# A sequence tower on one core: embedding, first convolution and feed-forward taken in two halves of 64 sequences

## The chip, the core and the metric

The program runs on one NeuronCore of a Trainium2 chip. Five engines work from queues of their own and meet through semaphores: TensorE (PE in the profile, with its weight loads as PEld), VectorE (DVE), ScalarE (ACT), GpSimd (POOL) and SyncE (SP), which issues most of the DMA transfers. The metric is the device time of one execution in microseconds (us); the times of several runs are given by their median.

## What is computed

128 sequences of 200 token ids go through an embedding and two layers, each a convolution over the positions (a product in frequency space, per channel) and a feed-forward; all has 64 channels per token. Behind that stand an attention, two expert stages and a state-space stage, which the change doesn't touch.

```
x = item_emb[input_ids] + pos_emb[None, :, :]
x = _ln(x, ln0_w, ln0_b)
for l in range(L):
    f = jnp.fft.rfft(x, axis=1, norm='ortho')
    w = (cw[l, :, :, 0] + 1j * cw[l, :, :, 1])[None]
    y = jnp.fft.irfft(f * w, n=seq_len, axis=1, norm='ortho')
    x = _ln(y + x, fln_w[l], fln_b[l])
    h = gelu(einsum('bsh,hf->bsf', x, d1_w[l]) + d1_b[l])
    h = einsum('bsf,fh->bsh', h, d2_w[l]) + d2_b[l]
    x = _ln(h + x, iln_w[l], iln_b[l])
```

## The kernel before

The positions of a sequence are held as 100 pairs, an even and an odd one. The array `region`, seen as `G.bp`, has the pair on its partition (100 rows, and a row of ones for a constant term), and on a row 128 features (two positions of 64 channels) by 128 sequences.

**Embedding** (`phase_embed`). GpSimd gathers rows of the table by their ids, 200 gathers of 128 rows (line 526). One gather has one position of all 128 sequences, sequences on partitions; eight make a tile. For each of 25 tiles TensorE turns the rows (line 574), VectorE adds the positions (line 646), two matmuls and ScalarE make the normalisation, VectorE applies it (line 653), ScalarE scales (line 596), and SyncE writes four rows of 64 KB into `region` (line 507), one for each pair of positions. So `region` is whole only with the last gather, since each gather holds all the sequences. Between tiles 3 and 9 TensorE and VectorE also make the lag kernels of both convolutions, the folded weights and the state-space matrices.

**Convolution** (`phase_conv`, a block of its own per layer). A channel's convolution is a product with a Toeplitz matrix. A step has 4 channels: SyncE loads their lagged copies from DRAM into one of two slots of `toep` (line 668), and TensorE makes, for each channel, each of the two output parities from each of the two input parities, 4 products of 128 columns (all sequences) with 4 weight loads (line 708). Each float32 product is two instructions. VectorE and ScalarE each copy half of a step out (lines 726 and 733). SyncE asks for the kernels of step t when step t-2 is done.

**Feed-forward** (`phase_ffn`). 32 tiles of 4 sequences, in a software pipeline written out by hand. VectorE takes the statistics of a tile (line 891, eight instructions), finds the reciprocal root with a guess and three Newton turns of small instructions, each of which waits for the one before (lines 901 to 925), and scales the rows (line 931). TensorE turns them (line 803), ScalarE copies (line 854), TensorE multiplies up (line 790), ScalarE applies the gelu (line 846), TensorE multiplies down with the kept input (lines 815 and 829), ScalarE copies (line 867), TensorE turns back (line 810), ScalarE squares (line 858), VectorE sums the squares (line 905) in the same Newton turns as a later tile, and writes the tile to `region` (line 949). In layer 0 VectorE's step t takes the statistics of tile t, scales tile t-1 and ends tile t-6. Four banks of PSUM, `pf`, hold the product up.

A block ends when all its engines have ended their part; only then does the next one start.

Of the kernel before, what the change touches and what calls it, by code (L numbers as in the profile page):

```python
# [5 lines left out]
F32 = mybir.dt.float32  # L6
# [28 lines left out]
CH = 4  # L35
ROOT = float(HID) ** 0.5
HALF_BITS = 1597463007.0

# [395 lines left out]

def phase_embed(nc, G):
# [3 lines left out]
    D, NT = G.dram, PAIR_TILES  # L439
    TILE_TOKENS = 2 * PAIR_TILE  # L440
    SLOTS = 4
    PREP = 3
    with ExitStack() as ctx:
# [3 lines left out]
        L = Norm(ctx, nc, sem, "e", PCOLS, 1e-12)  # L447
        ids = sb("e_ids", [NB, SEQ], I32)
        rows = sb("e_rows", [NB, SLOTS, TILE_TOKENS * HID])
        z = sb("e_z", [128, PCOLS])  # L450
        y = sb("e_y", [128, PCOLS])
        x0 = sb("e_x0", [128, 2, PCOLS])
        pos = sb("e_pos", [128, NJ])
# [7 lines left out]
        gain, rise = sb("e_gain", [HID, 1]), sb("e_rise", [HID, SEQ + 1])  # L461
        pz, pk0, pk1 = pt("e_pz"), pt("e_pk0"), pt("e_pk1")
        pk = [pk0, pk1]
        ids_here, loads = sem("ids_here"), sem("loads")
        rows_here = [sem(f"rows_here{i}") for i in range(SLOTS)]
        first_loads = sem("first_loads")
        z_turned, z_ready, x0_ready = sem("z_turned"), sem("z_ready"), sem("x0_ready")
        stored = [sem("stored0"), sem("stored1")]
        lag_copied, weighted, scaled = sem("lag_copied"), sem("weighted"), sem("scaled")
        prep_made, prep_copied, prep_out = sem("prep_made"), sem("prep_copied"), sem("prep_out")  # L470
        pairs = [(ids, D["ids"])]
        first_weights = [(G.ident, D["ident"]), (pos, D["pos"]), (G.center_m, D["center_m"]), (G.mean_m, D["mean_m"]),
                         (G.vec, D["vec"])]
        weights = [(G.flip, D["flip"]), (cw, D["cw"]), (dft, D["dft"]),
                   (d2t, D["d2t"]), (d2b, D["d2b"]), (d1, D["d1"]), (G.gelu_b, D["gelu_b"])]
# [4 lines left out]
        cleared, region_top = sem("cleared"), G.region[96:128, :]  # L480

        with nc.Block() as block:
            @block.sync
            def _(sp):
                for dst, src in pairs:
                    sp.dma_start(dst[:], src).then_inc(ids_here, 16)
                for dst, src in first_weights:
                    sp.dma_start(dst[:], src).then_inc(first_loads, 16)
# [7 lines left out]
                def kernels():  # L496
                    sp.wait_ge(prep_copied, 3)
                    for l in range(LAYERS):
                        sp.dma_start(G.lag_dram[l], lag[:, l, :]).then_inc(prep_out, 16)
                    sp.dma_start(G.rise_dram, rise[:]).then_inc(prep_out, 16)  # L500
                sp.wait_ge(cleared, 1)

                def step(t, k):
                    sp.wait_ge(x0_ready, t + 1)
                    for q in range(PAIR_TILE):
                        pair = q * NT + t
                        sp.dma_start(G.bp[pair:pair + 1, :, :], x0[:, k, q * NB:(q + 1) * NB]).then_inc(stored[k], 16)
                for t in range(NT):
                    step(t, t % 2)
                    if t == PREP + 2:  # L510
                        kernels()
                    if t == PREP + 4:
                        sp.wait_ge(prep_out, 16 * (LAYERS + 1))
                        for early in range(2):
                            load_toeplitz(sp, G, 0, early)
# [16 lines left out]
            def _(pe):  # L532
# [31 lines left out]
                def step(t, k):  # L564
                    m = t
                    if t == PREP:
                        lags()
                    if t == PREP + 1:
                        folds()
# [1371 lines left out]
```

## Time and profile before

| | us |
|---|---|
| median of 3 runs | 1655.79 (1655.44 to 1660.02) |
| the profiled execution | 1661.63 |
| its span, first to last instruction | 1659.7 |
| mean granted clock of TensorE | 0.894 of full speed |

| stage in the span | from | to |
|---|---|---|
| embedding, kernels and folded weights | 0 | 278.7 |
| convolution 0 | 278.7 | 343.0 |
| feed-forward 0 | 343.0 | 507.6 |
| convolution 1 | 508.9 | 573.0 |
| feed-forward 1 | 573.0 | 765 |
| the rest | 765 | 1659.7 |

In the page's 40 slices the first seven tell most: GpSimd is busy through six of them, TensorE is granted half of its clock there, and only then does the convolution begin. TensorE is busy 1407.3 us of the span, VectorE 912.9 us. A busy time is not a limit by itself: an engine that waits between dependent instructions can be full with gaps in it.

### The profile page before, as it was taken

The page shows a single profiled execution, that of the slowest core. Times are in us where ns is not written, and L with a number is a line of the kernel's source. Part 1 is how long each engine was busy: PE and PEld are TensorE (multiplying, and loading weights), DVE is VectorE, ACT ScalarE, POOL GpSimd, SP SyncE. Part 2 cuts the span into 40 slices and gives each one's busy share as a digit, 9 for nine tenths or more (in the row PEclk, how much of TensorE's full clock was granted, in tenths as well). Part 3 has the DMA queues.
Part 4 walks back from the last instruction along what each step waited for, and adds up shares of the span by engine and source line. Part 5 has one row for each costly group of instructions (what it writes and reads, how often), then busy time and mean ns, then how long its engine had stood idle before and what let it go on. Part 6 is the DMA issues. An engine that isn't in the chain of part 4 may idle for free. (4 is left out here: it accounts for less than half of the span.)

```text
span 1659.7 us, 28433 instructions
## 1 busy us (share of the span) xinstructions
PE 1407.3 (85%) x9260; PEld 745.6 (45%) x9260; DVE 912.9 (55%) x2818; ACT 846.3 (51%) x1413; POOL 352.8 (21%) x354
## 2 busy tenths in 40 slices
PE   2745545989997899995899886999889989999998
PEld 1311113944447744442555554444366634343343
DVE  4231111179993388875677773444356646666665
ACT  1233221147771177775787774777544424444443
POOL 7777770000000000002000004444265400000000
PEclk9755555989998999997999997999989979999999
DMA  5789993210001200002000000111100000000000
GB/s 78 47 74 55 53 54 31 87 30 2 1 1 49 62 1 2 1 1 80 1 2 2 2 2 23 48 48 48 39 0 0 0 1 20 26 20 26 20 25 28
DMA packets 61341, 45.16 MB, mean 27 GB/s; under 512 B 10042, under 2 KB 54211, under 8 KB 61112
## 3 DMA queue, kind: packets, MB, share of 16 engines
q1 hardware_dynamic: 54840, 37.25, 12.7%
q0 software_dynamic: 6400, 6.57, 5.8%
q8 instruction: 63, 1.03, 0.3%
q14 instruction: 38, 0.31, 0.1%
HBM read 21.96 MB, written 6.81 MB: 17 GB/s over the span
## 5 line engine op out<-in xcount | busy, mean ns | idle before, releaser
L526 POOL DMA_INDIRECT e_rows<-in_item_emb_dram,e_ids x200 | 189.0, 945 | 63.3 <-issue 60.0
L846 ACT ACTIVATE f_g<-f_pf,gelu_b 128x400 f32<-128x400 f32 x256 | 131.6, 595 | 22.1 <-PE f_pf L790 22.1
L708 PE MATMUL c_po<-region,toep 100*100 (+3 forms) x1024 | 122.3, 281 | 16.0 <-PEq L95 6.7
L1651 ACT ACTIVATE x_hm<-x_pf,x_b 128x512 f32<-128x512 f32 x100 | 68.7, 687 | 120.1 <-PE x_pf L1577 119.5
L708 PEld LDWEIGHTS c_po<-region,toep 100*100 100x100 f32 (+1 forms) x1024 | 118.8, 177 | 19.6 <-issue 19.5
L1705 DVE TENSOR_SCALAR x_hm<-x_pf,x_b 128x512 f32<-128x512 f32 x100 | 75.1, 751 | 75.2 <-PE x_pf L1577 70.2
L1003 POOL TENSOR_TENSOR a_wbase<-a_wbase,ident 128x128 f32<-128x128 f32 x2 | 1.2, 613 | 520.9 <-DMA a_wbase<-in_r_base_dram 520.9
L891 DVE BATCH_NORM_STATS2 f_stats<-conv_out 100x6 f32<-100x64 f32 x512 | 108.6, 220 | 0.0
L790 PE MATMUL f_pf<-f_z,d1c 64*64 64x400 f32 x1024 | 106.2, 532 | 2.7 <-ACT f_z L854 2.7
L653 DVE TENSOR_TENSOR e_y<-e_centered,e_rstd 128x512 f32<-128x512 f32 x25 | 17.3, 692 | 153.1 <-ACT e_rstd L167 153.1
L1577 PE MATMUL x_pf<-x_xn,x_w1c 64*128 64x512 f32 x400 | 101.2, 625 | 0.0
L829 PE MATMUL f_pv<-f_g,d2c 128*64 128x400 f32 x512 | 100.1, 512 | 0.0
L1584 PE MATMUL x_po<-x_hm,x_w 128*64 128x512 f32 x400 | 95.6, 599 | 0.1
L580 PE MATMUL e_centered<-e_z,center_m 128*128 128x512 f32 x50 | 50.4, 1110 | 43.1 <-DVE e_z L646 43.1
L733 ACT ACTIVATE conv_out<-c_po 100x512 f32 (+1 forms) x32 | 19.7, 615 | 123.0 <-PE c_po L708 123.0
L726 DVE COPY conv_out<-c_po 100x512 f32 (+1 forms) x32 | 22.2, 693 | 107.9 <-PE c_po L708 107.9
L574 PE MATMUL e_pz<-ident,e_rows 128*128 128x128 f32 x100 | 26.9, 424 | 63.9 <-DMA e_rows<-in_item_emb_dram,e_ids 63.9
L153 ACT ACTIVATE e_square<-e_centered 128x512 f32<-128x512 f32 x25 | 14.9, 597 | 123.1 <-PE e_centered L580 123.1
L867 ACT ACTIVATE f_c<-f_pv,d2bc 128x400 f32<-128x400 f32 x64 | 38.0, 594 | 54.9 <-PE f_pv L829 54.9
L146 PE MATMUL e_variance<-e_square,mean_m 128*128 128x512 f32 x50 | 50.9, 1121 | 17.2 <-ACT e_square L153 17.2
L1196 DVE TENSOR_TENSOR a_probs<-a_ps,a_mask 100x300 f32<-100x300 f32 x128 | 54.0, 464 | 19.5 <-PE a_ps L1069 18.9
L1381 DVE TENSOR_TENSOR r_xn<-r_centered,r_rstd 128x400 f32<-128x400 f32 x32 | 18.4, 575 | 83.7 <-ACT r_rstd L167 83.7
(255 smaller groups left out, 3082.9 us busy)
## 6 DMA issues: line engine op xcount, KB each, us to landing
toep<-lag_kernels SPq DMA_DIRECT2D x32, 314.1 KB
region<-e_x SPq DMA_DIRECT2D x100, 64.0 KB, 7.3
out_dram<-x_outs SPq DMA_DIRECT2D x25, 256.0 KB, 2.0
r_wa<-expert_w SPq DMA_DIRECT2D x64, 64.5 KB, 1.9
r_wb<-expert_w SPq DMA_DIRECT2D x64, 64.5 KB, 1.8
e_rows<-in_item_emb_dram,e_ids POOLq DMA_INDIRECT x200, 7.4
expert_w<-in_r_w_dram SPq DMA_DIRECT2D x1, 2193.0 KB, 7.7
e_dft<-in_dft_dram SPq DMA_DIRECT2D x1, 315.6 KB
```

What stands on the lines that cost most here:

```text
L146: pe.matmul(L.variance[:, 0:L.cols], G.mean_m[:], L.squares[slot][:, :], start=True, stop=True).then_inc(L.variance_ready, 1)
L526: pool.indirect_dma_start(rows[:, t % SLOTS, q * HID:(q + 1) * HID], None, D["item_emb"], bass.IndirectOffsetOnAxis(ap=ids[:, token:token ...
L708: mm = pe.matmul(po[k][bank][0:NJ, (2 * po_par + ch) * NB:(2 * po_par + ch + 1) * NB], toep[0:rows, k, 2 * bank + ch, a:a + SEQ - 1:2], G. ...
L790: mm = pe.matmul(pf[2 * ck + par][quad(side), 0:COLS], G.d1c[quad(par), layer, ck * 128 + side * HID:ck * 128 + (side + 1) * HID], z[quad( ...
L829: mm = pe.matmul(pv[quad(par), 0:COLS], G.d2c[:, layer, ck, :], g[:, k, 2 * ck + par, :], start=False, stop=(ck == 1), skip_group_check=True)
L846: act.activation(g[:, n % 2, 2 * ck + par, :], pf[2 * ck + par][:, 0:COLS], ACT.Gelu, bias=G.gelu_b[:, layer, ck:ck + 1]).then_inc(gelu_do ...
L891: dve.bn_stats(stats[:, n % 2, q, :], G.y_flat[:, first:first + HID]).then_inc(stats_ready, 1)
L1196: dve.tensor_tensor(probs[:, q % 2, side, :], ps[0:NJ, side, 0:3 * NJ], mask[:], ALU.mult).then_inc(probs_ready, 1)
L1577: pe.matmul(pf[par][ck % 2][:, :], w1c[quad(par), ck * 128:(ck + 1) * 128], xn[quad(par), k, :], start=False, stop=True).then_inc(up_made, 1)
L1584: mm = pe.matmul(po[par * HID:(par + 1) * HID, :], w2[:, ck, :], hm[:, par, ck, :], start=False, stop=(ck == FCH - 1), skip_group_check=True)
L1651: act.activation(hm[:, 0, ck, :], pf[0][ck % 2][:, :], ACT.Relu, bias=b1[:, ck:ck + 1]).then_inc(relu0, 1)
L1705: dve.tensor_scalar(hm[:, 1, ck, :], pf[1][ck % 2][:, :], b1[:, ck:ck + 1], 0.0, ALU.add, ALU.max).then_inc(relu1, 1)
```

## The change

**Rows and order.** The ids are laid out on the host in another order: 8 groups of 16 sequences, 25 gathers of 128 rows in each. In a gather the partition of the first 100 rows is the pair of positions, one sequence and parity to a gather. A group has 32 such blocks of 100 rows: 25 come with the gathers, and the 7 others lie in the 28 upper rows of the 25 gathers. Seven DMAs per group move them to partitions 0 to 99 (`Rows.move`). The number of gathers stays 200. No turning on TensorE and no write of rows into `region` by DMA is left.

**Normalising.** For every 8 sequences (a pair of tiles) VectorE adds the positions, takes 16 statistics and makes a reciprocal root and a shift with small dependent instructions (`normalise`), and ScalarE writes 16 pieces of 100 x 64 into `region` (`apply`). The scale and shift of this first normalisation go into the lag kernels and into a `rise` row, as layer 1 had it before.

**Two halves.** The first block gathers, normalises and applies 64 sequences; GpSimd goes 10 gathers further there. Then one block holds convolution 0 and feed-forward 0: TensorE convolves the first half, takes feed-forward steps 0 to 14, convolves the second half, and takes the other steps. GpSimd gathers the other 90 times there. Pairs 8 and 9 are normalised within the first half's convolution, pairs 10 to 15 between VectorE's feed-forward steps 1 to 15. Layer 0 loads its lag kernels twice, 32 times in all instead of 16.

**Three kernel blocks.** The two products with the same kernel (even from even, odd from odd) become one with both parities as its columns, in both layers: three weight loads per channel instead of four, over as many columns. `toep` has three slots, and the loops of the convolution are written out.

```diff
+    def gather(self, pool, G, first, last):
+        for i in range(first, last):
+            group, q = i // MAIN, i % MAIN
+            slot = group % ROW_SLOTS
+            if q == 0:
+                at_least(pool, self.applied, BLOCKS * (group - ROW_SLOTS + 1))
+            pool.indirect_dma_start(self.rows[:, slot, q * HID:(q + 1) * HID], None, G.dram["item_emb"],
...
+    def move(self, sp, group):
+        slot, use = group % ROW_SLOTS, group // ROW_SLOTS + 1
+        sp.wait_ge(self.early_here[slot], 16 * GATHERS * use)
+        sp.wait_ge(self.late_here[slot], 16 * (MAIN - GATHERS) * use)
+        for q in range(MOVED):
+            src = self.rows[NJ + 4 * q:NJ + 4 * q + 4, slot, 0:MAIN * HID].rearrange("r (g h) -> r g h", h=HID)
+            sp.dma_start(self.rows[0:NJ, slot, (MAIN + q) * HID:(MAIN + q + 1) * HID], src).then_inc(self.moved[slot], 16)
...
+        for ch in range(CH):
+            row = CH * t + ch
+            pe.matmul(bank[:, :, ch, :], kernels(ch, 1, NJ + 1), G.bp[:, row:row + HID + 1:HID, b:b + n], start=True,
+                      stop=False, skip_group_check=True)
+            for par in range(2):
+                mm = pe.matmul(bank[:, par, ch, :], kernels(ch, 2 - 2 * par, NJ), G.bp[0:NJ, (1 - par) * HID + row, b:b + n],
+                               start=False, stop=True, skip_group_check=True)
...
+                    for load in range(TOEP_SLOTS, 2 * CONV_STEPS):
+                        sp.wait_ge(C.made, load + 1 - TOEP_SLOTS)
+                        load_toeplitz(sp, G, layer, load)
+                        if load == CONV_STEPS - 4:
+                            R.move(sp, SUPERS // 2)
...
+                    for t in range(CONV_STEPS):
+                        C.tensor_step(pe, G, t, 0)
+                    for s in range(SECOND_HALF):
+                        step(s, s % 2)
+                    pe.wait_ge(R.applied, 2 * HALF_PAIRS * GATHERS)
+                    pe.wait_ge(gelu_done, 4 * SECOND_HALF)
+                    for t in range(CONV_STEPS):
+                        C.tensor_step(pe, G, t, 1)
...
+                    for t in range(0, CONV_STEPS, 2):
+                        C.vector_step(dve, G, t, 0)
+                        if t == 4:
+                            R.normalise(dve, HALF_PAIRS)
+                        if t == 12:
+                            R.normalise(dve, HALF_PAIRS + 1)
+                    pair = HALF_PAIRS + 2
+                    for t in range(SECOND_HALF + 1):
+                        step(t, t % 2)
+                        if t in NORMAL_AFTER:
+                            R.normalise(dve, pair)
+                            pair += 1
```

VectorE's queue in feed-forward 0 before, from the end of step 1 (`f_scaled` is the tile for TensorE, line 931) into step 2:

```order
L924 TENSOR_TENSOR f_trial<-f_trial,f_total 100x16
L925 SCALAR_TENSOR_TENSOR f_guess<-f_trial,f_guess 100x16
L931 TENSOR_TENSOR f_scaled<-conv_out,f_guess 100x512
L901 TENSOR_TENSOR f_diff<-f_stats 100x8
L902 TENSOR_TENSOR f_spread<-f_stats 100x8
```

And the same place after, where `t_rows` are gathered rows and `t_stats` their statistics:

```order
L1053 SCALAR_TENSOR_TENSOR f_guess<-f_trial,f_guess 100x16
L1059 TENSOR_TENSOR f_scaled<-conv_out,f_guess 100x512
L515 TENSOR_TENSOR t_rows<-t_rows,t_pos 100x1024
L519 BN_STATS t_stats<-t_rows 100x6 x16
L522 TENSOR_TENSOR t_mean<-t_stats 100x16
L523 TENSOR_TENSOR t_spread<-t_stats 100x16
L524 TENSOR_TENSOR t_diff<-t_stats 100x16
L525 SCALAR_TENSOR_TENSOR t_total<-t_diff 100x16
```

The whole of `normalise` (lines 515 to 536) stands between two steps of the feed-forward; six such pieces do.

SyncE's queue in the first half's convolution after, around the move of group 4:

```order
L694 DMA toep<-lag_kernels 100x4x201
L695 DMA toep<-rise 1x4x201
L495 DMA t_rows<-t_rows 100x1x64 x7
L694 DMA toep<-lag_kernels 100x4x201
L695 DMA toep<-rise 1x4x201
```

Before, one load followed another there; now the seven moves, and the wait for their gathers, stand ahead of the kernels of step 13.

## Rows read from the trace of the kernel before

**Rows 1.** Work by stretch: engines' busy us (instructions), granted clock, DMA share, GB/s.

```profile
0.00:278.70 278.70, 141.20 (x243) 52.82 (x244) 66.14 (x139) 70.55 (x107) 189.20 (x204) 0.61 0.78 57
278.70:343.00 64.30, 61.06 (x512) 59.44 (x512) 11.08 (x16) 9.83 (x16) 0.00 (x0) 0.95 0.24 70
343.00:508.90 165.90, 151.74 (x1088) 66.32 (x1088) 153.15 (x857) 114.65 (x225) 0.00 (x0) 0.94 0.02 5
508.90:573.00 64.10, 61.22 (x512) 59.30 (x512) 11.08 (x16) 9.84 (x16) 0.00 (x0) 0.96 0.24 71
```

**Rows 2.** The gather's line: duration ns min/median/max, first and last start; landing.

```profile
L526 POOL DMA_INDIRECT e_rows<-in_item_emb_dram,e_ids x200: 940/944/1112, 3.1 to 251.8; - x100
...
DMA to landing us min/median/max: 2.4/7.4/11.9
```

**Rows 3.** Timeline of VectorE in feed-forward 0: statistics, then one steady step.

```profile
343.24 0.97 DVE L891 BATCH_NORM_STATS2 f_stats<-conv_out 100x6 f32<-100x64 f32 x7
...
404.79 0.17 DVE L901 TENSOR_TENSOR f_diff<-f_stats 100x8 f32<-100x8 f32 x1
...
409.40 0.16 DVE L901 TENSOR_TENSOR f_diff<-f_stats 100x8 f32<-100x8 f32 x1
```

**Rows 4.** Timeline of VectorE, 504 to 506 us: dependent instructions with nothing between them.

```profile
504.80 0.17 DVE L915 TENSOR_SCALAR f_guess<-f_total 100x16 int32<-100x16 int32 x1
505.01 0.17 DVE L920 SCALAR_TENSOR_TENSOR f_trial<-f_guess 100x16 f32<-100x16 f32 x1
```

**Rows 5.** Timeline, SyncE's issue of four row writes: start us, us.

```profile
27.68 2.48 SPq L507 DMA_DIRECT2D region<-e_x  x4
```

**Rows 6.** SyncE's waits, 255 to 285 us: us in total, times, longest.

```profile
SPq L482 <- DMA region<-e_x: 6.5, 1, 6.5
```

**Rows 7.** Groups by form up to 770 us, VectorE: busy us, mean ns.

```profile
L931 DVE TENSOR_TENSOR f_scaled<-conv_out,f_guess 100x512 f32<-100x512 f32 x64 | 44.3, 692 | 2.4 <-DVE f_guess L925 0.3
```

**Rows 8.** Groups by form, ScalarE: busy us, mean ns.

```profile
L596 ACT ACTIVATE e_x<-e_y,vec 128x512 f32<-128x512 f32 x25 | 20.3, 813 | 19.0 <-DVE e_y L653 19.0
...
L324 ACT ACTIVATE m_prep<-m_lam 128x65 f32<-128x65 f32 x1 | 0.2, 241 | 0.0
```

**Rows 9.** Timeline of feed-forward 0: four gelus; VectorE in step 16; the last write.

```profile
401.95 2.05 ACT L846 ACTIVATE f_g<-f_pf,gelu_b 128x400 f32<-128x400 f32 x4 [0.26 <-PE f_pf L790]
...
412.79 0.69 DVE L931 TENSOR_TENSOR f_scaled<-conv_out,f_guess 100x512 f32<-100x512 f32 x1
...
506.89 0.69 DVE L949 TENSOR_TENSOR region<-f_pback,f_guess 100x512 f32<-100x512 f32 x1
```

**Rows 10.** Timeline of convolution 0, TensorE: its first two groups of instructions.

```profile
278.71 10.44 PE L708 MATMUL c_po<-region,toep 100*100 100x128 f32 x64 [5.93 <-PEq L482]
...
289.56 7.23 PE L708 MATMUL c_po<-region,toep 100*100 x64 [0.41 <-DMA toep<-lag_kernels]
```

**Rows 11.** Chain of waits: eight instructions of 64 columns at full clock.

```profile
1371.60 1.03 PE x_plog L1599 x8
```

**Rows 12.** Weight loads by form: count, busy us, mean ns of one.

```profile
L708 PEld LDWEIGHTS c_po<-region,toep 100*100 100x100 f32 x768 | 96.6, 177 | 9.2 <-issue 9.2
...
L1599 PEld LDWEIGHTS x_plog<-x_rwc,x_xn 128*128 128x128 f32 x200 | 25.6, 200 | 22.6 <-issue 18.9 <-DVE x_xn L1741 3.6
```

**Rows 13.** Work by stretch: start of convolution 0; two kernel loads in flight.

```profile
278.70:285.30 6.60, 6.59 (x31) 6.60 (x32) 0.69 (x1) 0.00 (x0) 0.00 (x0) 0.50 0.00 0
...
346.00:347.00 1.00, 0.00 (x0) 0.00 (x0) 0.93 (x8) 0.00 (x0) 0.00 (x0) 0.50 0.70 189
```

**Rows 14.** The page's DMA queues: packets, MB, share of 16 engines' span.

```profile
q0 software_dynamic: 6400, 6.57, 5.8%
```

**Rows 15.** Timeline of GpSimd, 95 to 125 us: two gathers.

```profile
103.16 0.95 POOL L526 DMA_INDIRECT e_rows<-in_item_emb_dram,e_ids  x1 [0.30 <-issue]
104.41 1.00 POOL L526 DMA_INDIRECT e_rows<-in_item_emb_dram,e_ids  x1 [0.30 <-issue]
```

**Rows 16.** Timeline of VectorE beside them: instructions with two inputs in SBUF.

```profile
102.43 0.75 DVE L354 TENSOR_TENSOR m_prep<-m_prep 128x65 f32<-128x65 f32 x4
```

More of the change, by code:

```diff
@@ L583, in _ @@
-                run_unrolled(pe, NT, 0, step)
+                pe.wait_ge(loads, 16 * len(weights))
+                for l in range(LAYERS):
+                    for c in range(2):
+                        mm = pe.matmul(pk[l][0:HID, 0:NLAG], cw[:, l, c, :], dft[:, c, :],
+                                       start=(c == 0), stop=(c == 1))
+                    mm.then_inc(prep_made, 1)
+                pe.wait_ge(lag_copied, 2)
+                pe.wait_ge(prep_copied, 2)
+                pe.wait_ge(weighted, 1)
@@ new lines, in _, with load_toeplitz @@
+                for pair in range(HALF_PAIRS):
+                    R.normalise(dve, pair)
+                    for part in work.get(pair, ()):
+                        part()
+def load_toeplitz(sp, G, layer, load):
+    t, slot = load % CONV_STEPS, load % TOEP_SLOTS
+    src = bass.AP(G.lag_dram.tensor, G.lag_dram[layer].offset + t * (CH * NLAG), [[2, NJ], [NLAG, CH], [1, SEQ + 1]])
+    sp.dma_start(G.toep[0:NJ, slot, :, :], src).then_inc(G.toep_here[layer][slot], 16)
+    sp.dma_start(G.toep[NJ:NJ + 1, slot, :, :], G.rise_dram[t * CH:(t + 1) * CH, layer, :].unsqueeze(0)
+                 ).then_inc(G.toep_here[layer][slot], 16)
@@ L775, in phase_ffn, with _ @@
         out_turned, out_ready = sem("out_turned"), sem("out_ready")
-        grouped = lambda a: a.rearrange("p (g c) -> p g c", c=HID)
+        front = not last
+        R, C = G.rows, Conv(nc, G, layer, sem, pf, NB // 2) if front else None
         with nc.Block() as block:
-            if not last:
+            if front:
                 @block.sync
                 def _(sp):
-                    for early in range(2):
+                    for load in range(TOEP_SLOTS, 2 * CONV_STEPS):
[3 more added lines that the diff above has]
+                            R.move(sp, SUPERS // 2)
+                        if load == CONV_STEPS + TOEP_SLOTS - 1:
+                            for group in range(SUPERS // 2 + 1, SUPERS):
+                                R.move(sp, group)
+                    sp.wait_ge(C.made, 2 * CONV_STEPS)
+                    for early in range(TOEP_SLOTS):
                         load_toeplitz(sp, G, 1, early)
+                @block.gpsimd
+                def _(pool):
+                    R.gather(pool, G, FIRST_GATHERS + AHEAD, SUPERS * MAIN)
             @block.tensor
@@ L836, in step @@
                         up(s, 1)
-                run_unrolled(pe, NT, 5 if last else 3, step)
+                if front:
+                    for t in range(CONV_STEPS):
[6 more added lines that the diff above has]
+                        C.tensor_step(pe, G, t, 1)
+                    for s in range(SECOND_HALF, NT + 3):
+                        step(s, s % 2)
+                else:
+                    run_unrolled(pe, NT, 5, step)
             @block.scalar
```

417 lines of the change are left out of this document (237 added, 180 removed).

## The prediction

> **What bounds the kernel now.** I read the work by stretch first [rows 1], since a mean over the kernel hides that its stages have different limits. Up to 278.7 us GpSimd works 189 us and nothing else is near full: this stage is 200 gathers at 1.25 us each, from 3.1 to 251.8 us [rows 2], and a tail. In the two convolutions TensorE is busy 61 of 64 us. In feed-forward 0 VectorE is busy 153 of 166 us and TensorE 152. Which of the two sets the end there shows only in VectorE's order in time: a steady step begins at 404.79 and the next at 409.40 us, 4.61 us [rows 3], and it is a chain of instructions that wait for one another, 0.21 us from start to start [rows 4], with no gap in it that another engine ends. So VectorE has no room: what is put into its queue there is added to the end.
>
> **What the change removes.** The convolution must no longer wait for gather 200 but for gather 100, which starts at 3.1 + 99 x 1.25 = 126.9 us. It lands after 2.4 to 7.4 us [rows 2]; I take 5. Then the seven moves. The trace has no transfer within SBUF; the nearest rows are the last four row writes of the stage, 512 packets, 2.5 us for the issue [rows 5] and 6.5 us more until they were there [rows 6], so 9 us; seven moves are 700 smaller packets. The low end is 4 us (issue, and the quickest landing [rows 2]); the high end 15 (9 x 700/512 is 12.3, and gathers run beside it). Then `normalise`: the added positions are 1024 columns, where 512 take 0.69 us [rows 7] and 16 take 0.17 [rows 4], so 1.2; 16 statistics at 0.14 each [rows 3], 2.3; 14 dependent small instructions at 0.21, 2.9, and two more, 0.2; in all 6.6 us. Then `apply`, 16 pieces of 64 columns: one alone takes 0.24 us (line 324) [rows 8], four in a row overlap (2.05 us for 400 columns each, 0.51 instead of some 0.6) [rows 9], and a scale and a bias add up to 0.2 (line 596) [rows 8]; 0.22 each, 3.5 us, between 2.6 and 5.3. With 1 us for the change of block the convolution starts at 126.9 + 5 + 9 + 6.6 + 3.5 + 1 = 152.0 us instead of 278.7. The turning, the old normalising and the 100 row writes go too, but they lay beside the gathers and give nothing of their own.
>
> **What it adds: the first half's convolution.** Of the step's 24 instructions 8 have 128 columns and 16 have 64. The first cost 7.23/64, less the pipeline's end, 0.11 us [rows 10]. For 64 columns the product alone would be 0.056 us, but each loads weights first. Eight instructions of 64 columns with 128 columns of weights took 1.03 us, 0.129 each [rows 11], at the full clock, and such a load is recorded at 200 ns against 177 for the 100 columns here [rows 12]. So the load sets the pace: 0.129 x 100/128 = 0.10 us. A step is 8 x 0.11 + 16 x 0.10 = 2.48 us; the bounds are 1.78 (no load shows) and 2.64. TensorE starts at half clock (0.50 up to 285.3 us [rows 13]), and the first 64 instructions then took 10.44 us against 7.23 [rows 10]: 3.2 us more. While two kernel loads are in flight the DMA share is 0.70 at 189 GB/s [rows 13], so 314 KB hold their engines 1.66 us, while the gathers take 38% of them (5.8% of the span for 200 [rows 14], 0.48 us of each 1.25). 1.66/0.62 = 2.7 us a step in this half. SyncE's queue then matters: the moves of group 4 stand behind load 12, that is at 3.2 + 10 x 2.7 = 30.2, land at 39.2, and load 13 behind them 3.9 later (one load fills a step of 3.5 us and a wait of 0.4 [rows 10]), at 43.1. Three steps and a copy of 0.6 more: 51.8 us. VectorE's pair 9 ends at 45.8 and is hidden. Feed-forward starts at 203.8 us.
>
> **Feed-forward, first part.** VectorE's steps 0 to 15 took 66.3 us before (343.1 to 409.4 [rows 3]). Six `normalise` are queued between them; behind each stand the next tile's statistics and scaling, for which TensorE and then ScalarE wait. 6 x 6.6 = 39.6 us, all on the path, 105.9 in all: 309.7 us. TensorE will idle in each piece and lose its clock, 3.2 us each time as above, but these fall into the 6.6 us that VectorE takes; if that cover failed, five times 3.2, 16 us. `apply` lies beside VectorE's next step, except the last, on which TensorE waits: 3.5, 313.2 us. The gathers are done by then: 90 x 1.25 from 152.5 give 265, with landing, moves, `normalise` and `apply` 289. They have 24 us to spare.
>
> **Second half and rest.** The convolution, now without gathers, 16 x 2.48 + 3.2 = 42.9. Then a copy of 0.7, VectorE's step 16 up to the scaled tile, 3.4 (409.40 to 412.79), from there the old course to the last write, 94.8 (412.79 to 507.6) [rows 3, 9], and 1 for TensorE's clock: 456.0 us. Before it was 507.6, so 51.6 are saved, of 126.7 that the start had gained. Convolution 1 has the same columns and fewer loads, 8 instructions of 256 at 0.22 and 16 of 128 at 0.11, 3.5 us a step; with 3.2 for the clock and 0.6 for the copy it is 60.3 where the stretch took 64.1 [rows 1], and some 0.3 of that is the boundary: 3.5 saved, since the third slot takes the wait for the loads away. Nothing behind it changes. The profiled execution took 1661.6 us, 1661.6 - 55.1 = 1606.5; the median is 5.8 lower, and I take the same 55.1 off it: **1601 us**.
>
> **Two rules weighed.** A load from 100 partitions shows a share of 0.70 and not more with two in flight [rows 13]. The Trainium skill, DMA: Bandwidth & Descriptors, section on why a DMA increments its semaphore by 16, says that a transfer is spread over the largest number of engines up to 16 that divides the slowest dimension of both sides; for 100 partitions that is ten, and with the row for the constant on one more the trace agrees. By it the moves, from 4 partitions to 100, run on four engines: that is the rival of slow moves below.
>
> GpSimd's gathers kept their 1.25 us (103.16 to 104.41; one lasted 1.00 instead of 0.94) [rows 15] while VectorE ran instructions with two inputs in SBUF [rows 16]. The Trainium skill, SBUF — State Buffer, section "Who interferes with whom", says that an instruction of VectorE with two inputs in SBUF contends with one of GpSimd that reads SBUF, and one of them blocks. By that rule the gathers of the second half slow down; the trace doesn't agree so far.
>
> **The rivals.** (1) *VectorE's two-input work slows the gathers, and the whole becomes slower.* Second-half gathers at p us set the second convolution's start at 176.6 + 90 p; that binds from p = 1.52, and eats the whole gain at 2.13. At twice the pace, 2.5, it is 401.6, 88 more: 1689. For it: VectorE will be full beside the gathers, as it was not before. Against it [rows 15, 16]. (2) *Weight loads hide*: the second half's convolution takes 1.78 a step, 11 less; the first is held by DMA anyhow: 1590. Against it [rows 11, 12]. (3) *Slow moves*: 15 us instead of 9, once ahead of the start and once ahead of load 13, 12 together: 1613. For it: few partitions on the one side, more packets than the row writes. (4) *The normalising fits into VectorE's queue*, and the gathers are the limit, at 289 instead of 313: 1577. Against it [rows 3, 4]: no free time. (5) *The three blocks do nothing*: 3.5 lost, 1605, inside the forecast's own range.
>
> **How the numbers follow.** My sum, with its own range of 1588 to 1612 (landing and `apply` at their ends), (5) included: 0.61. Weight loads hide 0.12, slow moves 0.14, normalising hidden 0.07, slow gathers 0.06. The range takes in (2), (3) with the uncovered clock, and (4): 1575 to 1626. A difference of 0.3%, 5 us, is about what a measurement of this kernel can tell from none. Faster by more: 0.92, from all cases but slow gathers and some of their milder form; within it 0.02; slower 0.06.
>
> **What would show it.** The convolution's first instruction near 152 us; 51 to 52 us until the feed-forward's first statistics; VectorE without gaps up to 310 us, six pieces of 6.6 us among its steps; a gather each 1.25 us up to 265; convolution steps of 2.5 us in the second half and 3.5 in layer 1; the last write of layer 0 near 456 us. A gather slower than 1.5 us, moves much longer than 9, or gaps in VectorE's queue would make it wrong.

## The result, and the profile after

The changed kernel takes 1649.68 us (median, 1646.71 to 1655.71), the kernel before 1658.18 on the same chip: a ratio of 0.9953, 95% interval 0.9943 to 0.9962. It is faster by 8.5 us, where 55.1 were forecast, and 1649.68 lies outside the range of 1575 to 1626. Five of the twenty executions show a mean granted clock of 0.93 and the others one of 0.87, at like times; the trace kept is one of the latter.

By the profiled executions (span 1659.7 before, 1647.0 after) the stages went like this:

| step of the prediction | forecast us | measured us |
|---|---|---|
| first convolution starts at | 152.0 | 153.0 |
| first half's convolution, up to the first statistics | 51.8 | 70.9 |
| feed-forward up to the last write of the second half | 109.4 | 110.3 |
| second half's convolution | 42.9 | 70.3 |
| from there to the last write of layer 0 | 99.9 | 96.6 |
| last write of layer 0 ends | 456.0 | 501.2 |
| convolution 1 | 60.3 | 59.6 |

Two rows miss, by 19.1 and 27.4 us, and both are half convolutions. The work by stretch shows why (columns as in [rows 1], whose stretches these answer to): embedding, first half, feed-forward, second half, feed-forward, convolution 1.

```profile
0.00:153.00 153.00, 14.32 (x43) 9.62 (x44) 83.16 (x357) 46.99 (x134) 107.67 (x114) 0.61 0.23 49
153.00:223.50 70.50, 70.21 (x384) 70.02 (x384) 17.68 (x76) 15.36 (x40) 53.12 (x56) 0.50 0.43 98
223.50:334.00 110.50, 75.57 (x478) 32.20 (x478) 97.93 (x571) 83.51 (x198) 34.85 (x35) 0.81 0.10 19
334.00:404.60 70.60, 70.23 (x384) 70.05 (x384) 6.46 (x12) 4.46 (x8) 0.00 (x0) 0.50 0.21 61
404.60:501.20 96.60, 85.98 (x610) 38.16 (x610) 90.35 (x478) 63.51 (x125) 0.00 (x0) 0.96 0.04 11
502.70:562.30 59.60, 58.15 (x384) 51.51 (x384) 11.07 (x16) 9.79 (x16) 0.00 (x0) 0.96 0.25 72
```

The column to read is the granted clock, the third from the right. In both half convolutions it is 0.50 from end to end, 1.2 GHz, while TensorE is busy 70.2 of 70.5 us and its weight loads as long. Before, the convolution over all sequences had 0.95 [rows 1], and 0.50 only for its first 6.6 us [rows 13].

The timeline of TensorE at the start of the first half's convolution (start us, us, line; 2 instructions are one float32 product), then two of VectorE's copies:

```profile
153.00 0.72 PE L721 MATMUL f_pf<-region,toep 101*100 101x128 f32 x2 [60.55 <-PEq L580]
153.51 0.81 PE L724 MATMUL f_pf<-region,toep 100*100 100x64 f32 x4
154.12 0.69 PE L721 MATMUL f_pf<-region,toep 101*100 101x128 f32 x2
...
157.65 0.69 DVE L738 COPY conv_out<-f_pf 100x512 f32<-100x512 f32 x1 [4.50 <-PE f_pf L724]
166.39 0.69 DVE L738 COPY conv_out<-f_pf 100x512 f32<-100x512 f32 x1 [8.06 <-PE f_pf L724]
```

A channel, six instructions, takes 1.10 us, and VectorE copies every second step, so a step is 8.74/2 = 4.37 us instead of the forecast 2.48. No instruction waits: there is no idle time in brackets after the first row.

The rest of the sum held, up to a few us. The gather's line against [rows 2], SyncE's moves, VectorE's first instruction behind them, and ScalarE's writes:

```profile
L484 POOL DMA_INDIRECT t_rows<-in_item_emb_dram,t_ids x200: 939/944/1915, 3.0 to 267.8; - x100
...
DMA to landing us min/median/max: 2.4/2.7/4.8
```

```profile
131.82 4.90 SPq L495 DMA_DIRECT2D t_rows<-t_rows  x7
...
139.12 1.23 DVE L515 TENSOR_TENSOR t_rows<-t_rows,t_pos 100x1024 f32<-100x1024 f32 x1 [11.77 <-DMA t_rows<-t_rows]
...
145.78 5.46 ACT L546 ACTIVATE region<-t_rows,t_shift,t_guess 100x64 f32<-100x64 f32 x16 [12.93 <-DVE t_shift L536]
```

The moves take 7.3 us from issue to use (9 forecast), the normalising 145.78 - 139.12 = 6.66 (6.6), the writes 5.46 (3.5, stated bound 5.3).

### The profile page after: what moved, and what is told of

It is laid out like the page before. It is cut to its first block and busy times, and to the rows that moved or that the text cites. A ratio compares the mean times of both kernels' runs of the same rounds, so it can differ in the third digit from the quotient of the medians.

```text
span 1647.0 us, 28305 instructions
## 1 busy us (share of the span) xinstructions
PE 1366.5 (83%) x9188; PEld 781.0 (47%) x9188; DVE 977.1 (59%) x3300; ACT 864.5 (52%) x1568; POOL 358.7 (22%) x354
## 5 line engine op out<-in xcount | busy, mean ns | idle before, releaser
L484 POOL DMA_INDIRECT t_rows<-in_item_emb_dram,t_ids x200 | 195.4, 977 | 72.8 <-issue 59.7
L721 PE MATMUL f_pf<-region,toep 101*100 101x128 f32 x256 | 89.0, 452 | 67.4 <-PEq L580 60.5
L546 ACT ACTIVATE region<-t_rows,t_shift,t_guess 100x64 f32<-100x64 f32 x256 | 87.4, 485 | 73.8 <-DVE t_shift L536 73.8
L724 PEld LDWEIGHTS f_pf<-region,toep 100*100 100x100 f32 x512 | 107.2, 288 | 0.0
L724 PE MATMUL f_pf<-region,toep 100*100 100x64 f32 x512 | 104.2, 359 | 0.0
L721 PEld LDWEIGHTS f_pf<-region,toep 101*100 101x100 f32 x256 | 57.7, 284 | 68.2 <-issue 60.7
L738 DVE COPY conv_out<-f_pf 100x512 f32<-100x512 f32 x16 | 11.1, 692 | 115.3 <-PE f_pf L724 115.3
L744 ACT ACTIVATE conv_out<-f_pf 100x512 f32<-100x512 f32 x16 | 9.6, 597 | 118.5 <-PE f_pf L724 118.5
L893 PE MATMUL f_pz<-flip,f_scaled 100*128 100x100 f32 x256 | 38.1, 275 | 36.4 <-DVE f_scaled L1059 36.4
L880 PEld LDWEIGHTS f_pf<-f_z,d1c 64*64 64x64 f32 x1024 | 33.8, 136 | 67.5 <-issue 62.2
```

The lines of the kernel that those rows point to most:

```text
L484: pool.indirect_dma_start(self.rows[:, slot, q * HID:(q + 1) * HID], None, G.dram["item_emb"], bass.IndirectOffsetOnAxis(ap=self.ids[:, i: ...
L546: act.activation(G.bp[0:NJ, par * HID:(par + 1) * HID, b], self.rows[0:NJ, slot, cols + g * HID:cols + (g + 1) * HID], ACT.Identity, bias= ...
L721: pe.matmul(bank[:, :, ch, :], kernels(ch, 1, NJ + 1), G.bp[:, row:row + HID + 1:HID, b:b + n], start=True, stop=False, skip_group_check=True)
L724: mm = pe.matmul(bank[:, par, ch, :], kernels(ch, 2 - 2 * par, NJ), G.bp[0:NJ, (1 - par) * HID + row, b:b + n], start=False, stop=True, sk ...
L880: mm = pe.matmul(pf[2 * ck + par][quad(side), 0:COLS], G.d1c[quad(par), layer, ck * 128 + side * HID:ck * 128 + (side + 1) * HID], z[quad( ...
```

## Experiments: what holds the clock down

Four explanations were open: the convolution's mix of products keeps the clock low (A), it stays low because TensorE comes to it from idling (C), its weight loads have this pace at any clock (D), or transfers pace it (B).

**Wide products ahead of each half.** The result of `wide` is not used.

```diff
+                def wide(count):
+                    for _ in range(count):
+                        pe.matmul(pz[:, :].rearrange("p (g c) -> p g c", c=128), G.center_r[:],
+                                  G.center_r[:].unsqueeze(1).to_broadcast([128, 4, 128]), start=True, stop=True,
...
+                    wide(20)
                     for t in range(CONV_STEPS):
                         C.tensor_step(pe, G, t, 0)
...
                     pe.wait_ge(gelu_done, 4 * SECOND_HALF)
+                    wide(20)
```

> Twenty wide products (512 columns, one pass, result unused) stand ahead of each half's convolution, so that TensorE comes to it from busy work and not from idling. What it tells apart is why the granted clock stayed at 0.50 through both halves' convolutions (16 steps of 4.37 us each). Theory A, the mix of the convolution itself holds the clock low: the clock is up at the first steps and falls back to 0.50 within the convolution; most steps stay at 4.37 us, the 20 products cost some 6 to 8.5 us each time (0.43 us each at half clock, less once it rises), a few quick steps give back 2 to 6 each: 1655 to 1664 us against 1649.7 for the changed kernel. Theory C, the cold start alone kept it low: the clock stays at 1.00, a step is 2.4 to 2.7 us, each half takes 39 to 43 us instead of 70, and the whole is 2 x (27 to 31 - 8) less, 1604 to 1612. Theory D, the weight loads have this pace at any clock: granted clock up, steps 4.37 all the same, 1664.

1613.53 us, ratio to the kernel before 0.9722 (0.9678 to 0.9765). Work by stretch in the first half:

```profile
156.00:159.00 3.00, 3.00 (x9) 2.32 (x8) 0.00 (x0) 0.00 (x0) 2.39 (x3) 0.56 0.15 33
...
165.00:168.00 3.00, 3.00 (x32) 3.00 (x32) 0.00 (x0) 0.60 (x1) 2.21 (x3) 1.00 0.62 178
...
200.00:205.00 5.00, 5.00 (x30) 5.00 (x29) 0.18 (x2) 3.99 (x12) 3.78 (x5) 0.50 0.36 93
```

And TensorE's timeline: the wide products, a channel soon after them, and the channel behind a wait.

```profile
153.78 7.08 PE L930 MATMUL f_pz<-center_r 128*128 128x512 f32 x20 [61.71 <-PEq L580]
161.25 0.42 PE L721 MATMUL f_pf<-region,toep 101*100 101x128 f32 x2
161.51 0.50 PE L724 MATMUL f_pf<-region,toep 100*100 100x64 f32 x4
161.85 0.42 PE L721 MATMUL f_pf<-region,toep 101*100 101x128 f32 x2
...
196.34 0.75 PE L721 MATMUL f_pf<-region,toep 101*100 101x128 f32 x2 [3.69 <-DMA toep<-rise]
196.88 0.81 PE L724 MATMUL f_pf<-region,toep 100*100 100x64 f32 x4
197.49 0.69 PE L721 MATMUL f_pf<-region,toep 101*100 101x128 f32 x2
```

With the clock raised to 2.4 GHz a channel takes 0.60 us, a step 2.4: the forecast pace. D falls. The convolution's own mix, which had not raised the clock in 70 us, keeps it for over 30, so A in its plain form falls too, and C stands. Then the step that the prediction had priced came out: SyncE's moves stand ahead of load 13, TensorE waits 3.69 us for it, and behind the wait the clock is 0.50 again and a channel takes 1.1 us to the end of the half. The second half had no such wait and held 1.00 throughout.

**No reloads.** The lag kernels of layer 0 are loaded for its first three steps only; the other 29 of its 32 loads are left out, so the output is not the reference's.

```diff
-                        load_toeplitz(sp, G, layer, load)
...
-        pe.wait_ge(self.toep_here[slot], 32 * (load // TOEP_SLOTS + 1))
+        pe.wait_ge(self.toep_here[slot], 32)
```

> The lag kernels of layer 0 are loaded for steps 0 to 2 only, and every step reads these three slots: 29 of 32 loads are left out, with their 15 MB of transfers. Theory B (the transfers, or the waits for them, pace the convolution): the step falls from 4.37 to 2.5 us and each half from 70 to 43, 1596 in all. Theories A, C and D: the step stays at 4.37 us at a granted clock of 0.50, and the whole within 2 us of 1649.7.

1650.24 us, ratio 0.9960 (0.9939 to 0.9981), as the changed kernel. The two half convolutions:

```profile
153.00:223.00 70.00, 69.12 (x380) 68.93 (x379) 17.71 (x76) 15.70 (x40) 53.15 (x56) 0.50 0.13 30
334.00:404.00 70.00, 70.00 (x384) 69.82 (x384) 6.46 (x12) 4.18 (x7) 0.00 (x0) 0.50 0.00 1
```

In the second half there is no transfer at all left (0.00 in the column before the last), and its 384 instructions take the same 70 us. B falls.

**Wide products within the convolution**, one per channel, and one per step:

```diff
         for ch in range(CH):
             row = CH * t + ch
+            if ch % 1 == 0:
+                self.wide(pe, G)
```

(`ch % 4` in the second run.)

> One wide product (512 columns, one pass, result unused) stands ahead of each of the four channels of a step, in both halves of convolution 0. Theory A (the mix holds the clock low, wider products in it raise it): granted clock near 1.00 after the first steps; a step is 2.48 us and four times 0.21 to 0.30, 3.3 to 3.7 us instead of 4.37, so each half takes 55 to 62 us instead of 70 and the whole 16 to 30 us less than 1649.7: 1620 to 1634. If the mix still holds it low: 4.37 and 4 x 0.45, 6.2 us a step, 58 more, 1708. Theory D (the loads' pace at any clock): clock up, 5.2 us a step, 27 more, 1677. Theory B (DMA traffic sets the step): wide products hide beside the loads' wait, 4.37, no change.

> One such wide product per step of four channels, a quarter of the run beside it. Theory A: it depends on how much the mix lacks. If this is enough, the clock rises, a step is 2.48 and 0.25, 2.7 us, each half 45 us and the whole 1600; if not, the clock stays at 0.50, a step is 4.37 and 0.45, 4.8 us, and the whole 1664. Theory D: 4.6 us a step, 1657. Theory B: no change, 1650.

1710.13 (1.0317, 1.0275 to 1.0360) and 1667.44 us (1.0058, 1.0040 to 1.0077): slower by 60 and 18 us than the changed kernel, about what the added work costs at half clock. The first run's first half:

```profile
153.00:251.00 98.00, 97.85 (x436) 88.92 (x437) 17.56 (x76) 15.11 (x39) 64.17 (x68) 0.50 0.29 75
```

The first case expected of it, a clock near 1.00 and 1620 to 1634 us, missed. The same wide products that raise the clock in a row of 20 don't raise it scattered among the others, at four to a step.

**Narrow products ahead.** With the moves spread as in the next run, 24 float32 products of 128 columns replace the 20 wide ones, the shape of convolution 0 before:

```diff
-                        pe.matmul(pz[:, :].rearrange("p (g c) -> p g c", c=128), G.center_r[:],
...
+                        pe.matmul(pz[0:NJ, 0:128], G.center_m[0:NJ, 0:NJ], G.center_m[0:NJ, :], start=True, stop=True,
```

> As the run with wide products ahead and the moves spread (1610.2 us), with 24 float32 products of 128 columns (100 x 100 weights, 48 instructions, the shape of convolution 0 before) in place of the 20 wide ones, result unused. If products of that shape raise the clock, as they did in convolution 0 before (after 6.6 us, 32 instructions): 6.6 us and 16 x 0.113, 8.4 us ahead of each half instead of 7.1, then 2.39 us a step; 1613 us. If they don't: 48 x 0.206, 9.9 us, and both halves at 4.37 us a step: 1666 us.

1611.73 us (0.9704, 0.9687 to 0.9720).

```profile
158.00:160.00 2.00, 2.00 (x12) 2.00 (x11) 0.00 (x0) 0.00 (x0) 1.68 (x2) 0.50 0.18 33
160.00:162.00 2.00, 2.00 (x18) 2.00 (x18) 0.00 (x0) 0.00 (x0) 1.39 (x3) 0.90 0.13 25
162.00:198.00 36.00, 35.28 (x352) 34.87 (x350) 13.34 (x53) 9.36 (x23) 27.46 (x29) 1.00 0.63 149
```

They start at 153.66, and the clock rises near 160.4 (1.00 for four fifths of the second stretch), 6.7 us later, as in [rows 13]. So the row that the forecast took its 3.2 us from holds for products of 128 columns, each behind a weight load; it doesn't hold for the half's mix, two thirds of whose instructions have 64. That was the error. Both A and C have a part: a half that starts at 0.50 stays there, since its mix doesn't raise the clock, and one that starts at 1.00 keeps it as long as no wait falls in. Which feature of the mix matters, its columns or its share of weight loads, no run separates.

**Moves spread.** As with 20 wide products ahead, and SyncE issues two moves behind each of loads 9 to 12.

```diff
-                        if load == CONV_STEPS - 4:
-                            R.move(sp, SUPERS // 2)
+                        if 9 <= load < 13:
+                            R.move(sp, SUPERS // 2, range(2 * load - 18, min(2 * load - 16, MOVED)))
```

> As the run with twenty wide products ahead of each half, and SyncE issues the seven moves of group 4 two at a time behind loads 9 to 12 instead of all behind load 12. In that run TensorE then waited 3.69 us for load 13, and from there on its clock was 0.50 and a step 4.37 us instead of 2.38. Theory A2 (idling is what loses the clock): no wait over 1 us, granted clock 1.00 to the end of the first half, 16 steps of 2.39 us, its end at 199 to 200 us instead of 209.5, and 1603.5 us against 1613.5. Rival B2 (the convolution's own mix loses the clock after some time, and the wait only fell together with it): steps go to 4.37 near the same place, 1610 to 1613. Rival B3 (the moves' traffic delays the loads wherever they stand): waits of 0.5 to 2 us at several steps, 1607 to 1613.

1610.16 us (0.9714, 0.9694 to 0.9734). First half's convolution:

```profile
160.70:199.40 38.70, 37.92 (x377) 37.50 (x377) 16.45 (x71) 9.36 (x23) 29.40 (x31) 1.00 0.61 153
```

The longest wait for a load is now 0.4 us, the clock holds to the end, and TensorE ends at 199.4 as expected. So the wait lost the clock, not time spent on the mix (B2) nor the moves' traffic (B3). But the whole gained 3.4 us and not 10: pair 9's normalising now ends at 199.7, ScalarE writes it ahead of its last copy, and feed-forward starts at 205.84. The gain went into the next wait.

## Experiments: what each part brings

**Not halved.** All sequences are gathered and normalised in the first block, convolution 0 and feed-forward 0 are as in layer 1.

```diff
-            phase_embed(nc, G)
-            phase_ffn(nc, G, 0)
+            phase_embed(nc, G)
+            phase_conv(nc, G, 0)
+            phase_ffn(nc, G, 0)
```

> Halving undone: all 200 gathers, moves, normalisings and writes in the first block, then convolution 0 over all 128 sequences (three kernel blocks, a block of its own), then feed-forward 0 without normalising in it. If the halves' slow steps have eaten what the early start gained: last gather at 252, 26 us from a last gather to the convolution as in the changed kernel, 278; convolution as layer 1's, 60, 338; feed-forward 0 as before, 164: 502 to 503 where the changed kernel ends layer 0 at 501.2, so 1649 to 1653 us. If the halving brought something even so (it then has to be hidden in another stage): 1656 us or more. The clock should rise in this convolution as in layer 1 (0.50 for some 5 us, then 1.00).

1653.33 us, ratio 0.9976 (0.9963 to 0.9988). The convolution over all sequences, at the start and after:

```profile
283.50:288.70 5.20, 5.18 (x18) 4.38 (x19) 0.69 (x1) 0.00 (x0) 0.00 (x0) 0.50 0.00 0
288.70:343.50 54.80, 53.62 (x368) 47.61 (x366) 10.39 (x15) 9.82 (x16) 0.00 (x0) 1.00 0.26 78
```

The clock rises there after 5.2 us, and 60 us do for the whole convolution, where two halves take 141. The halved kernel is only 3.6 us quicker (1649.68): of the 130.5 us by which its convolution starts earlier (153.0 against 283.5), 81 go back in the convolution, 39 in six normalisings on VectorE's path (6 x 6.5) and 5.5 in the writes ahead of the second half. That leaves 5; in the two traces layer 0 ends at 501.2 and 506.8.

**Four kernel blocks**, in both layers, in the halved kernel:

```diff
-            pe.matmul(bank[:, :, ch, :], kernels(ch, 1, NJ + 1), G.bp[:, row:row + HID + 1:HID, b:b + n], start=True,
...
+            for par in range(2):
+                pe.matmul(bank[:, par, ch, :], kernels(ch, 1, NJ + 1), G.bp[:, par * HID + row, b:b + n], start=True,
```

> Three kernel blocks undone: the product with the shared kernel is made once for each parity, four weight loads and 32 instructions to a step, over as many columns, in both layers; halves, gathers and slots as changed. The loads set the pace in the halves: 32 instructions at 0.170 us (half clock) are 5.44 us a step instead of 4.37, 17 more in each half, and 3 to 4 in convolution 1, 37 in all: 1687 us. If three blocks do nothing: 1650. If the clock rises with this mix: 32 at 0.093, 3.0 us a step, 1606.

1684.98 us, ratio 1.0171 (1.0151 to 1.0192); 35.3 more than the changed kernel, 37 were expected.

The first half by stretch, and TensorE's timeline in it:

```profile
153.00:240.00 87.00, 85.16 (x511) 85.19 (x512) 17.68 (x76) 15.18 (x40) 64.07 (x68) 0.50 0.33 84
```

```profile
161.20 0.54 PE L724 MATMUL f_pf<-region,toep 100*100 100x64 f32 x2
161.53 0.54 PE L722 MATMUL f_pf<-region,toep 101*100 101x64 f32 x2
```

Two instructions of 64 columns start every 0.33 us, 0.167 each at half clock, and TensorE works 85.2 us where three blocks take 70.2 over the same columns. The saved weight loads are worth 15 us in each half; the clock stays at 0.50 with this mix too. In convolution 1, at full clock behind its start, they are worth little: from its first product to its last copy it takes 59.3 us with four blocks and 58.2 with three, 1.1 less where 3 to 4 were expected.

## Experiments: a version that uses it

**Wide products where TensorE waits anyway.** 14 in the first block behind its last normalising, 14 ahead of the second half's last write, 24 behind feed-forward 0.

```diff
+                    pe.wait_ge(R.normal_ready, 2 * HALF_PAIRS)
+                    wide(14)
                     pe.wait_ge(R.applied, 2 * HALF_PAIRS * GATHERS)
```

> The wide products stand where TensorE waits anyway: 14 in the first block once the last normalising of the first half is made (ScalarE then writes for 5.5 us more), 14 between the last normalising of the second half and its last write, and 24 behind the last step of feed-forward 0, while VectorE ends it. Moves spread as in the run beside it. If a pause of 1 to 2 us between the wide products and the convolution keeps the clock: 7 and 7.5 us less than with the products on the path, and some 3 us less in convolution 1, which needs no start at half clock: 1603.5 - 17.5 = 1586 us. If such a pause loses it: both halves at 4.37 us a step, as in the changed kernel, 1646 to 1650.

1623.71 us in the median, but its eight runs lie anywhere from 1604.51 to 1649.87, so no one ratio describes it. One execution, of 1636.68 us, shows both outcomes:

```profile
140.00:147.00 7.00, 0.00 (x0) 0.00 (x0) 4.82 (x26) 0.00 (x0) 5.22 (x5) 1.00 0.13 28
156.00:183.00 27.00, 24.26 (x240) 23.93 (x239) 9.39 (x38) 8.16 (x21) 20.50 (x21) 0.99 0.55 124
188.00:212.00 24.00, 22.92 (x126) 22.73 (x125) 8.45 (x39) 7.25 (x19) 18.24 (x19) 0.50 0.40 102
324.00:326.00 2.00, 2.00 (x20) 2.00 (x20) 0.03 (x1) 0.00 (x0) 0.00 (x0) 0.90 0.03 8
326.00:391.00 65.00, 65.00 (x359) 65.00 (x358) 6.44 (x12) 4.18 (x7) 0.00 (x0) 0.50 0.22 65
```

A pause of 2.38 us ahead of the first half didn't lose the clock. But the first row tells against taking much from that: in this execution the clock stood at 1.00 before any wide product, and from 100 to 148.5 us, where TensorE had no instruction at all. Why it kept the clock there, where the changed kernel's trace has 0.50, is open. The waits behind the pause did lose it: one of 3.79 us for a load (SyncE now stood 4.0 us at the gathers of group 4), and one of 1.87 us ahead of the second half, after which the clock fell within it and did not rise again there.

**Products beside the last writes.** So TensorE gets one wide product for each of ScalarE's 16 last pieces; the first half's last pieces go into the second block for that.

```diff
+                def beside_apply(pair):
+                    for piece in range(GATHERS):
+                        pe.wait_ge(R.applied, pair * GATHERS + piece)
+                        wide(1)
+                    pe.wait_ge(R.applied, (pair + 1) * GATHERS)
```

> A version meant to use what the runs so far showed. One wide product stands beside each of the 16 pieces that ScalarE writes last ahead of each half's convolution (the first half's last writes go into the second block for that), so TensorE works without a pause of over 0.4 us up to the convolution; 24 more behind feed-forward 0 as in the run with hidden products. The moves of group 4 stand two at a time behind loads 10 to 13, pair 9 is normalised behind the last copy of VectorE in the first half and written behind the last copy of ScalarE. If idling alone loses the clock: first convolution from 153.3 at full clock, TensorE's part ends at 191.5, pair 9 on the path, first statistics of feed-forward 196.8 (224 in the changed kernel), 110.2 later the second convolution, 307, its end 345.2, layer 0's end 442.4 (501.2), convolution 1 some 3 us shorter: 1649.7 - 61.8 = 1588 us. If the spaced products do not raise the clock, or it is lost at the start: 1635 to 1650, spread from run to run as with the hidden products.

1601.57 us, ratio 0.9652 (0.9626 to 0.9678), not 1588. Both halves started at full clock, though not by the products alone: in this execution too it had stood at 1.00 with TensorE idle, from 100 to 152.7 us. Then a wait of 1.3 us for load 11, which SyncE issues behind the first two moves, lost it in the first half (0.50 from 190 to 208 us), and the first block ended 7 us late.

**Moves last**, behind the first half's last load, and a shorter first block:

```diff
-                        if 10 <= load < 14:
-                            R.move(sp, SUPERS // 2, range(2 * load - 20, min(2 * load - 18, MOVED)))
+                        if load == CONV_STEPS - 1:
+                            R.move(sp, SUPERS // 2)
...
-AHEAD = 10
+AHEAD = 4
```

> As the run with products beside the last writes (1601.6 us), with two differences. There TensorE waited 1.3 us for load 13 between the spread moves, the clock fell at about 189 us, and the last steps of the first half took 4.37 us; now all seven moves of group 4 stand behind load 15, the last of the first half. And the first block ended only at 152.6 us there, 9 us after GpSimd's last gather of the block though VectorE was done at 145.4; now GpSimd goes 4 gathers ahead and not 10. Theory (only idling loses the clock): first half's convolution from 153 to 191.5 at full clock, pair 9 normalised from 192 to 198.5, first statistics at 198.7 instead of 210.4: 1601.6 - 11.7 = 1590 us. Rival (the clock is lost in the first half whatever stands in SyncE's queue): 1600 to 1602.

1595.84 us, ratio 0.9608 (0.9579 to 0.9637): the quickest here, 63 us under the kernel before and 54 under the changed one. Its first half's convolution, with the first block ending at 146.5 us:

```profile
146.48 6.87 PE L930 MATMUL f_pz<-center_r 128*128 128x512 f32 x16 [53.78 <-PEq L580]
153.19 0.38 PE L721 MATMUL f_pf<-region,toep 101*100 101x128 f32 x2
```

```profile
153.00:192.00 39.00, 38.28 (x379) 37.73 (x377) 11.58 (x41) 9.35 (x23) 29.29 (x32) 1.00 0.58 140
```

Full clock from the first to the last step. Here the 16 products raised it themselves, from 0.52 in the mean of 146 to 153 us. The second half has 1.00 from 311.2 to 350 us as well. First statistics at 199.64, 198.7 expected; in all 1590 were expected.

## Why the prediction was wrong, step by step

**The step that failed** is "TensorE starts at half clock ... 3.2 us more", used in both half convolutions. It took the price of the cold start from a stretch whose products have 128 columns, and carried it to a stretch whose instructions are for two thirds half as wide. In the runs the half's mix never left 1.2 GHz by itself (70 us, twice, and again without transfers), so the low clock cost not 3.2 us once but nearly 2 us in each of 16 steps. Second half: 16 x (4.37 - 2.48) = 30.2, less the 3.2 already counted, is 27.0 of the 27.4 missed. First half: 16 x (4.37 - 2.7) = 26.7, less 3.2 and less 4.8 of a stall that didn't come, is 18.7 of 19.1. No rival of the prediction held this, and so the range left it out.

**The pace of the step** was right: 2.48 us at full clock, 2.4 measured, and 38.7 us for 16 steps. The load, not the product, sets it: with four blocks the same columns took 85.2 us instead of 70.2, and an instruction of 64 columns takes 0.167 us at half clock. The change of clock from 0.50 to 1.00 takes a channel from 1.10 to 0.60 us. The 2.7 us that the prediction took for the first half, for transfers that share their engines with the gathers, did not show: those 38.7 us, 2.42 a step, are of the first half with the gathers running.

The Trainium skill, TensorE: Matmul & The Clock Gate, Part 1 on the clock gate, says: "the default state is throttled, and activity releases the throttle". The trace agrees where 20 wide or 24 narrow products run in a row; it differs for the half's mix, where TensorE counts as busy 70.2 of 70.5 us and the clock stays at 0.50.

**The queue of load 13 behind the moves** was forecast as a stall of 4.8 us (43.1 for the load, when its step was due at 3.2 + 13 x 2.7 = 38.3). In the changed kernel it cost nothing, since at 4.37 us a step SyncE had time (no wait for a load in either half). At the forecast pace it came, 3.69 us, and took the clock with it. The slow convolution had covered the stall that a quick one has.

**VectorE's path** held: six pieces of 6.3 to 6.6 us, 6.6 forecast, and the stretch 110.3 against 109.4. One piece on VectorE's timeline, its first and last instruction:

```profile
260.42 1.22 DVE L515 TENSOR_TENSOR t_rows<-t_rows,t_pos 100x1024 f32<-100x1024 f32 x1
...
266.87 0.17 DVE L536 SCALAR_TENSOR_TENSOR t_shift<-t_mean,t_guess 100x16 f32<-100x16 f32 x1
```

**The start** came within 1 us by luck: the moves were 1.7 us quicker and the writes 2.0 us slower than taken, and what ended the block was neither, as told below under the block with gathers. A piece of the writes is 0.34 us; the stated bound of 5.3 is 0.33 a piece, though its terms, 0.24 and up to 0.2, allowed 0.44. **Convolution 1** saved 4.5 us, 3.5 forecast (its terms, 16 x 3.52 + 3.2 + 0.6, give 60.1, not 60.3). From its first product to its last copy it took 63.1 us before, 59.3 with four blocks in the changed kernel and 58.2 with three. So most of the gain came with the third slot and the loops written out, and 1.1 us with the saved loads.

**Rivals.** Slow gathers (1): the pace stayed at 1.25 us, but not quite untouched, as told below. Loads that hide (2): no, 2.4 us a step. Slow moves (3): no, 7.3 us. On how many engines they ran no view shows; the ten of 16 engines that the prediction names for a kernel load are a share of 0.63, and the constant's row is one small transfer, so the 0.70 of [rows 13] doesn't settle it. Normalising that fits in (4): no, VectorE was busy 97.9 of 110.5 us and the sum of its chain held. Three blocks that do nothing (5): no, 35 us in the halved kernel as it runs, 30 of it in the two halves at half clock.

## What to carry to other kernels

A warm-up price belongs to the mix of products it was read from. When a change makes products narrower, ask of the new mix itself whether it raises the clock, and price the stage at both levels; TensorE busy at 100% says nothing on that, the column of the granted clock does. Where a load-bound stretch can't raise the clock but keeps it, a few wide products beside a wait ahead of it pay, and a wait of over 1 us inside it cost, each time here, its own length and the rest of the stretch at half pace.

## What the runs showed of the hardware

**The clock has a memory.** The same sequence of products runs at 0.50 for 70 us or at 1.00 for 38 us, by what came before it. Waits of 3.69, 3.79, 1.87 and 1.3 us inside or ahead of it were followed by 0.50; pauses up to 0.4 us were not, and one of 2.38 us was not. Those of 3.79, 2.38, 1.87 and 1.3 us lie in two executions whose clock had stood at 1.00 through 48 us and more without an instruction of TensorE, so the length of a pause alone doesn't tell what becomes of the clock. The Trainium skill, TensorE: Matmul & The Clock Gate, section "HAM oscillation — how this bites in real kernels", tells of a kernel that waits for a transfer in each turn of its loop and comes back throttled each time. The 3.69 us wait agrees, with the addition that this stretch doesn't recover.

**GpSimd and VectorE do meet.** Where VectorE added positions, two inputs in SBUF, a gather was held: the one at 139.31 beside VectorE's instruction at 139.12.

```profile
138.06 0.95 POOL L484 DMA_INDIRECT t_rows<-in_item_emb_dram,t_ids  x1 [0.30 <-issue]
139.31 1.85 POOL L484 DMA_INDIRECT t_rows<-in_item_emb_dram,t_ids  x1 [0.30 <-issue]
```

Each of the seven gathers that took over 1.3 us overlaps one of these 16 instructions of VectorE, 1.22 us long. The instructions in [rows 16] took 0.19 us each, so the rows against rival (1) could hardly have shown it. The rule that the rival came from is real here, 1.85 us instead of 0.95; but the mean of 200 gathers is 977 ns against a median of 944, some 6.6 us in all. The 0.9 us of the gather at 139.31 lay on the path, since the last gather of the first block set that block's end.

**A block with gathers ends late.** The last gather of the first block and the first of the next in the changed kernel:

```profile
142.72 0.94 POOL L484 DMA_INDIRECT t_rows<-in_item_emb_dram,t_ids  x1 [0.30 <-issue]
153.62 0.94 POOL L484 DMA_INDIRECT t_rows<-in_item_emb_dram,t_ids  x1 [9.96 <-POOLq L580]
```

The same 9.96 us stand there in the runs with products beside the last writes, with wide and with narrow products ahead, without reloads and with four blocks, whatever the other engines did: ScalarE's writes ended at 151.24 in the changed kernel, and with products beside the last writes VectorE was done at 145.4 and the block ended at 152.6. With 104 gathers instead of 110 VectorE ended last, at 146.1, and the block at 146.5. So the ten gathers ahead, and not the writes, set the start of 153.0; without them it would have been some 151.6 (the writes' end and the 0.4 us of that last change of block, an estimate). What GpSimd does in the 9.96 us no trace shows.
